# Splitting the score maxima into two parts before they are transposed, in a two-layer attention kernel

**Profiler page.** One profiled execution on the slowest core, in us unless ns is written; L12 is line 12 of the kernel. 1 busy time (PEld: TensorE's weight loads), 2 busy tenths in 40 slices (PEclk: granted clock), 3 DMA queues, 4 the chain that ended last, 5 costly groups with the idle time before them and its releaser, 6 DMA issues.

```text
span 450.4 us, 10447 instructions
## 1 busy us (share of the span) xinstructions
PE 416.5 (92%) x3684; PEld 371.5 (82%) x3684; DVE 349.9 (78%) x775; ACT 243.1 (54%) x475; POOL 167.5 (37%) x180
## 2 busy tenths in 40 slices
PE   3969999999999999999999999999999999989995
PEld 3856799879896898779897998789887998679884
DVE  1577568968988789868988789868997799868564
ACT  6336536564736564656636564656646472647223
POOL 7710116042633245043623255043704252334524
PEclk9959999999999999999999999999999999999999
DMA  7980620045001520053001610052001600110000
GB/s 259 328 242 3 170 74 1 1 120 126 25 3 49 129 67 24 1 149 91 23 1 48 166 50 1 16 154 71 23 1 53 164 23 4 26 54 23 1 2 23
DMA packets 19705, 31.46 MB, mean 70 GB/s; under 512 B 2256, under 2 KB 12000, under 8 KB 19424
## 3 DMA queue, kind: packets, MB, share of 16 engines
q1 hardware_dynamic: 19680, 31.13, 24.0%
HBM read 16.16 MB, written 2.11 MB: 41 GB/s over the span
## 4 chain that ended last, share of the span: by engine, by line
issue 37%; PE 27%; POOL 17%; DVE 11%; DMA 4%; ACT 2%; POOLq 1%; SPq 1%; DVEq 0%
PE bk L1003 6%; POOL hT_lo_part L431 4%; POOL s L471 3%; PE bk L1028 3%; PE bk L1118 3%; PE bk L1080 3%; PE bk L1012 2%; PE bk L1152 2%; PE bk L1053 2%; DMA KS<-mask_scratch 2%; DVE mx L742 2%; POOL acc L460 1%; POOL x L440 1%; PE bk L994 1%; POOL x L464 1%
## 5 line engine op out<-in xcount | busy, mean ns | idle before, releaser
L742 DVE TENSOR_REDUCE mx<-bk 128x2 f32<-128x512 f32 x128 | 84.1, 684 | 8.2 <-PE bk L1053 7.8
L1053 PE MATMUL bk<-KS,QS 126*128 126x256 f32 x256 | 54.0, 299 | 5.0 <-DVE mx L742 4.1
L1080 PE MATMUL bk<-QS,KS 128*128 128x256 f32 x256 | 53.7, 302 | 0.3
L451 POOL TENSOR_TENSOR adj_i<-adj_i,edge 128x880 f32<-128x880 f32 x8 | 15.3, 1919 | 100.8 <-DVE cnt L768 100.8
L611 ACT ACTIVATE cw_f<-bk 128x512 f32<-128x512 f32 x64 | 36.3, 595 | 26.4 <-PE bk L1080 25.5
L1053 PEld LDWEIGHTS bk<-KS,QS 126*128 126x128 f32 x256 | 39.4, 194 | 9.8 <-DVE mx L742 8.1
L471 POOL TENSOR_TENSOR s<-s,mx 128x320 f32<-128x320 f32 x32 | 23.3, 729 | 60.7 <-DVE mx L893 60.7
L1080 PEld LDWEIGHTS bk<-QS,KS 128*128 128x128 f32 x256 | 37.7, 188 | 9.8 <-issue 5.7
L611 ACT ACTIVATE PT_late<-bk 128x512 f32<-128x512 f32 x64 | 36.3, 596 | 7.1 <-PE bk L1080 6.1
L431 POOL TENSOR_TENSOR hT_lo_part<-hT_lo_part_f,cw 128x512 fp32r<-128x512 f32 x24 | 32.0, 1334 | 17.4 <-DVE cw L793 17.2
L514 ACT ACTIVATE hT_lo_part_f<-bk,col 128x256 f32<-128x256 f32 x64 | 26.8, 472 | 16.4 <-PE bk L1003 15.8
(11 more groups left out here) (153 smaller groups left out, 1122.0 us busy)
## 6 DMA issues: line engine op xcount, KB each, us to landing
QS<-qp SPq DMA_DIRECT2D x24, 256.0 KB, 4.3
KS<-kp SPq DMA_DIRECT2D x24, 256.0 KB, 3.6
adj_i<-in_adj SPq DMA_DIRECT2D x8, 440.0 KB, 3.3
xt<-in_x SPq DMA_DIRECT2D x8, 256.0 KB, 3.2
x<-in_x SPq DMA_DIRECT2D x8, 256.0 KB, 2.7
out<-acc SPq DMA_DIRECT2D x8, 256.0 KB, 2.2
ow_lo_f<-in_ow_w SPq DMA_DIRECT2D x1, 1280.0 KB, 10.7
gw<-in_gat_w SPq DMA_DIRECT2D x1, 1280.0 KB, 14.2
```

Of the source, the lines that this page charges most:

```text
L742: nc.vector.tensor_reduce(mx[:, t, n:n + 2], S_BK[j % 2][:].rearrange("p (h q) -> p h q", h=2), AX_X, ALU.max).then_inc(max_done, 1)
L1053: last = mm(S_BK[j % 2][:, i * L:(i + 1) * L], QS[0:SCORE_K, n + i, t * P:(t + 1) * P], KS[0:SCORE_K, n + i, :], start=True, stop=True)
L1080: last = mm(ST_BK[n % 2][:, t * L:(t + 1) * L], KS[:, n, t * P:(t + 1) * P], QS[:, n, :], start=True, stop=True)
```

**Old kernel.**

- time, median of 3 runs: 453.01 us
- time of the profiled execution: 452.2 us
- its span: 450.4 us
- TensorE busy (PE): 416.5 us, 92%
- VectorE busy (DVE): 349.9 us, 78%
- ScalarE busy (ACT): 243.1 us, 54%
- score maxima, L742, 128 instructions: 84.1 us, 684 ns each
- remainder of the maxima, L761, 24 instructions: median 412 ns each
- VectorE idle until ScalarE's high part is there: 4.3 us in 9 waits

**Reference program.**

```python
normed = _adaln(x, cond, w_adaln1, b_adaln1)
q, k, v = ...                                    # 16 heads of 16 features
scores = jnp.einsum('bqhd,bkhd->bhqk', q, k) / scale
attn = jax.nn.softmax(scores, axis=-1)           # subtracts each row's maximum
x = x + attn_out @ wo.T + bo
x = x + gelu(adaln2(x) @ w1.T + b1) @ w2.T + b2
# second layer: graph attention on x, 16 heads, 20 neighbours, two directions
```

**Modification.** The maxima are split before the transposes instead of after them. VectorE, right behind the maxima in its order, copies the group's maxima rounded into `mx_parts` and subtracts that copy for the remainder, both over 128 partitions. The transposes then have twice as many columns in their stationary operand, one ScalarE copy takes both parts out of PSUM, and one DMA moves both rows of `QS`. VectorE no longer works on the maxima behind ScalarE. The calls move with it: the first split stands behind unit 4 (counted from 0), the second behind unit 8, the third behind unit 15 and ahead of `kvT`. The calls of the transposes on TensorE stay where they were; they now wait on the split.

```diff
 # VectorE
-                def middle_maxima(g):
+                def split_maxima(g):
...
-                    n = MAX_HEADS[g][1] - MAX_HEADS[g][0]
-                    dve.wait_ge(mx_hi, NMAX * a + g + 1)
-                    nc.vector.tensor_tensor(mxp[0:n, g % 2, 1], MAX_BK[g][0:n, 0:L], mxp[0:n, g % 2, 0],
-                                            ALU.subtract).then_inc(mx_mid, 1)
+                    first, end = MAX_HEADS[g]
+                    high = mx_parts[:, :, 2 * first:first + end]
+                    dve.wait_ge(max_done, NH * a + end)
+                    dve.wait_ge(mxT_psum, NMAX * a)
+                    nc.vector.tensor_copy(high.bitcast(F32R),
+                                          mx[:, :, first:end]).then_inc(mx_split, 1)
+                    dve.wait_ge(mx_split, 2 * (NMAX * a + g) + 1)
+                    nc.vector.tensor_tensor(mx_parts[:, :, first + end:2 * end], mx[:, :, first:end],
+                                            high, ALU.subtract).then_inc(mx_split, 1)
...
-                maxima(0, 1, 2, 3, 4, 5)
-                middle_maxima(0)
-                maxima(6, 7, 8)
-                middle_maxima(1)
+                maxima(0, 1, 2, 3, 4)
+                split_maxima(0)
+                maxima(5, 6, 7, 8)
+                split_maxima(1)
...
                 maxima(13, 14, 15)
+                split_maxima(2)
                 if b is not None:
                     dve.wait_ge(sfT_hi, ND * (b + 1))
                     ... (kvT, then sfT_lo)
-                    if k == 0:
-                        middle_maxima(2)
 # TensorE, called as before: maxima(0) behind scores(5), maxima(1) behind scores(8)
-                    pe.wait_ge(max_done, NH * a + end)
+                    pe.wait_ge(mx_split, 2 * (NMAX * a + g + 1))
                     for t in range(NT):
-                        last = nc.tensor.transpose(MAX_BK[g][0:end - first, t * P:(t + 1) * P], mx[:, t, first:end], ident)
+                        last = nc.tensor.transpose(MAX_BK[g][0:2 * (end - first), t * P:(t + 1) * P],
+                                                   mx_parts[:, t, 2 * first:2 * end], ident)
 # ScalarE
-                    nc.scalar.activation(mxp[0:end - first, g % 2, 0], MAX_BK[g][0:end - first, 0:L],
-                                         ACT.Copy).then_inc(mx_hi, 1)
+                    nc.scalar.activation(mxp[0:rows, g % 2], MAX_BK[g][0:rows, 0:L], ACT.Copy).then_inc(mx_out, 1)
 # SyncE
-                    for r in range(2):
-                        sp.dma_start(QS[ROW_MAX + r:ROW_MAX + r + 1, first:end, :].bitcast(F32),
-                                     mxp[0:end - first, g % 2, r].bitcast(F32)).then_inc(m_stack[g], 16)
+                    sp.dma_start(QS[ROW_MAX:P, first:end, :].bitcast(F32),
+                                 mxp[0:2 * (end - first), g % 2].bitcast(F32)).then_inc(m_stack[g], 16)
```

**After the run.** Slower: a run takes 4.1% more time than it did.

The kernel became slower: 470.78 us (median of 4 runs, 469.52 to 472.52) against 452.63 us of the kernel before, which is now the median of four runs. The ratio is 1.0413 (95% interval 1.0382 to 1.0443).

The account below looks back on a forecast made before the run. TensorE, busy 92% of the span and in order, was taken to set the pace. 2.05 us in each of seven steps and 1.2 us in the first made 15.5 us, less 1.5 us recovered: 453 + 14 = 467 us, range 460 to 471.

Parts of the forecast that it names:

- That TensorE would stand still at the transposes: TensorE, in order and busy 92% of the span: a wait before a transpose holds back every matmul behind it; 15.5 us.
- The second group: Second transposes of a step: start at about 180.4 instead of 179.09, after unit 8's maximum and the split; 1.3 us lost.
- the price of the split in the first group: First transposes: two VectorE instructions of about 0.16 us, 0.35 us with the gap, after unit 4's maximum; 0.45 us lost.
- the allowance for recovery: Whole kernel: of the 15.5 us lost in all steps, 1.5 us were let be recovered.
- The third group: Last transposes of a step: split ends at 188.3 instead of a start at 188.10, `kvT` comes later; 0.3 us lost.
- The first step: First of the eight steps, which has no MLP: some 1.2 us lost.
- The other side: VectorE as true limit between the groups: 24 x 0.41 us less two short splits, and 4.3 us, come off; about 447 us; faster by over 1% 4%.

**Why the direction was right and the size too small.**

The forecast was a kernel slower by 14 us, at 467 us, with a range of 460 to 471 us, which is 7 to 18 us more than before. It became slower by 18.2 us, 470.78 us against 452.63 us. In each step the maxima go to TensorE in three groups of transposes; the first two stand among the matmuls of the MLP, the third behind unit 15, the last of the 16 units of scores (counted from 0).

**That TensorE would stand still at the transposes was right, and it is the main cause.** The forecast was that the transposes, called at the same places among the matmuls as before, would now wait for the maxima of one more unit of scores and for the split, and that TensorE, which works in order, would lose that time. In the changed kernel TensorE idles 16.6 us in front of the transposes, of a span that grew by 17.3 us. With the transposes called two places further on in the MLP loop and the rest of the change kept, these waits were 1.5 us and the kernel took 456.33 us instead of 470.78 us. So some 14 of the 18.2 us are the place of the transposes against the split, not the work that was added.

**The second group was sized about right.** The forecast was 1.3 us per step: unit 8's maximum (0.69 us), which can't begin before TensorE has finished that unit's scores, and the split behind it. The distance from the first to the second transposes grew from 2.71 to 3.92 us in a steady step, by 1.21 us. In the kernel before, the mere demand for one more unit of maxima, with no split at all, brought the kernel to 460.37 us, 8.2 us more than the 452.13 us it took in the same comparison; in its trace, 6.6 us of that lie between the first and the second transposes of the seven steps with an MLP.

**The step that failed is the price of the split in the first group.** Two VectorE instructions of about 0.16 us were taken from a small `tensor_scalar` elsewhere in the step, which gave 0.45 us lost per step. That duration was right where GpSimd is idle: the copy and the subtraction of the second group take 0.16 and 0.17 us. In the first group GpSimd works through the addition of a bias to `x1` (1.27 us) at that moment, and the copy took 0.96 to 1.12 us in six steps; in one of them it ended within 0.03 us of the addition. In the last step the addition had already ended, and the copy took 0.16 us. The trace of the kernel before already had this addition in its way:

```profile
175.92 1.28 POOL L440 TENSOR_TENSOR x<-x,row 128x512 f32<-128x512 f32 x1
```

It ends at 177.20, which is 0.87 us after the maximum of unit 4 (175.64 + 0.69 = 176.33), where the first split was to stand, and the forecast took no account of it. From the third group to the next first one a steady step grew by 1.26 us, not by 0.45. Summed over the seven steps with an MLP (the first of the eight has none), that stretch grew by 7.5 us where 3.2 us had been forecast. With GpSimd kept from that addition until the first split was through, the copy took 0.16 us in each of those seven steps and the kernel 464.60 us, 6.2 us less.

The Trainium skill, "SBUF — State Buffer", section "Who interferes with whom", says that a VectorE copy or cast in the mode that uses both SBUF ports shuts out a GpSimd instruction, and is shut out by one, for the whole instruction, while a `tensor_reduce` never contends on trn2. The trace agrees: beside the addition the copy lasted until the addition had ended, and the reduction of unit 4, which overlaps the same addition, took 0.69 us as the one of unit 8 did with GpSimd idle. In which mode the copy ran is not shown.

**Two smaller terms were too large, and the allowance for recovery was wrong.** The third group was put at 0.3 us per step; the stretch before it grew by 0.08 us in a steady step, and the wait behind it for `kvT`, an operand of the graph layer's matmuls, stayed at 0.22 us. The first step was put at 1.2 us and grew by about 0.5 us. Against the sum stood 1.5 us that were to be recovered. TensorE's waits for `sf`, another result of VectorE, did fall, from 2.2 to 1.4 us, the largest fall among its waits within the steps, but the forecast's separate 1.5 us did not appear: a steady step grew by 2.55 us, more than the 2.05 us forecast for it before any recovery. Over the seven steps with an MLP the stretches up to the first, second and third transposes grew by 7.5, 8.6 and 0.8 us where 3.2, 9.1 and 2.1 us had been forecast. So the total came as close as it did partly by luck, since the terms that were too large, by 2.5 us with the first step's, offset part of the 4.3 us missing in the first group.

**The other side did not come about.** The fear was that VectorE is the limit between the groups, so that a 412 ns subtraction less per group and 4.3 us less of waiting for ScalarE would make the kernel faster. The waits for ScalarE did go, but VectorE's time was not what ended the steps: its idle time before `v` (the sum of the MLP's output and `x1`), ended by TensorE, rose from one wait of 3.9 us to 12.6 us in eight, and with the transposes called later it was one wait of 3.9 us again.

The parts are then: one more unit to wait for, 8.2 us; GpSimd's addition ahead of the first copy, 6.2 us; and by subtraction some 3.8 us for the rest. Each of the first two was measured by a run of its own. That they add up was not measured, but the traces fit it: over the seven steps the stretch up to the first transposes stays 1.6 us longer than in the kernel before when GpSimd is kept from its addition, and the stretch from there to the second ones is 1.9 us longer in the changed kernel than with the mere demand for one more unit. That is 0.2 to 0.3 us per group and step, near the 0.35 us of a split with GpSimd idle. The kernel with later transposes stays 4.2 us above the kernel before. Its trace has most of this time in the stretch that holds the first two groups (0.53 of some 0.6 us per step), and TensorE's weight loads for the transposes still wait 7.8 us for the split (0.7 us for the maxima in the kernel before); how much of the 4.2 us this explains is open.

**What to carry to other kernels.**

When a step is added ahead of an instruction of an engine that is nearly always busy, as TensorE was here for 92% of the span, move that instruction's place in the program by as much, or it holds up everything behind it; here calling the transposes two places further on gave back 14.4 us. Ask of each wait whether it is for work that the waiting engine has only just issued, since nothing then stands between the two to fill the wait. And look in the trace of the kernel before for what GpSimd does at the moment of a small VectorE copy between SBUF tiles: 0.16 us alone was 1 us beside a GpSimd addition of 1.27 us.

**What was not expected of the hardware.**

- A VectorE copy of 8 elements per partition with rounding took 0.16 us with GpSimd idle and 0.96 to 1.12 us when a GpSimd addition of 1.27 us ran at its start. The subtraction behind it, with two inputs in SBUF, took 0.30 us instead of 0.17 us where GpSimd had just begun its next copy.
- Twice the columns in the transposes' stationary operand cost nothing that counts: a matmul of a pair took a median of 273 ns against 271 ns, and ScalarE's copy of 8 or 16 rows 373 ns, as that of 4 or 8 rows had.
